# Laying out the masked queries of the row maxima by query instead of by head, in an attention and mixture-of-experts kernel

## The chip, the cores and the metric

One core of one Trainium2 chip runs the whole program. The metric is the device time of one execution in microseconds (us). A profile of one further execution, taken by the hardware profiler, shows every instruction of every engine: PE (TensorE matmuls), PEld (TensorE weight loads), DVE (VectorE), ACT (ScalarE), POOL (GpSimd), SP (SyncE, here a DMA queue).

## The reference, cut to what matters

The input is 16 sequences of 512 tokens with 128 features; there are 16 heads of 8 features. A layer norm is followed by attention with relative positions, a residual, and a mixture-of-experts layer.

```python
content = einsum('bhqd,bhkd->bhqk', q, k)
relative = einsum('bhqd,qkd->bhqk', q, rel_k[clip(k - q, -128, 128) + 128])
w = softmax((content + relative) / sqrt(8), axis=-1)
out = einsum('bhqk,bhkd->bhqd', w, v) + einsum('bhqk,qkd->bhqd', w, rel_v[...])
```

Softmax needs the maximum of each row of scores (one row for each sequence, head and query, over 512 keys). The kernel computes approximate scores in f16 ahead of the real ones, only to take these maxima, and the change touches only that part.

## The kernel before, in words

The sequences are handled in eight pairs. A **turn** handles one pair in 128 **slots** (`turn` at lines 887, 1122 and 1535, one for each engine, each an order written out by hand; engines meet through semaphores). In every slot, PE does three things in a row, and does some others at fixed slots:

1. `scores` (line 813): the real scores of one slot into one of two PSUM banks `sc`. A slot belongs to a block of 128 queries by 128 keys. Is the block **near** the diagonal (10 of 16 blocks, 80 of 128 slots), four matmuls with 128 columns (line 827) and eight with 64 columns (line 833) are issued, each with its own weights; is it **far** (48 slots), one matmul with 512 columns (line 824). PE waits here until ACT has done the exponential of the slot before the last.
2. `natural` (line 794): the approximate scores of the *next* pair, for 8 queries in all 16 heads at once, that is 128 rows. Two matmuls go into one of two PSUM banks `mix`: line 810 with the weights `lq` (a view of the tile `Qb`, the masked queries) and 512 key columns, and line 811 with the weights `le` (a view of `Qn`) and 256 or 384 columns of the relative table. DVE's `row_max` (line 1347, instruction at 1353) then reduces that bank to one column of maxima, and frees the bank.
3. `values` (line 836), every second slot: two steps of the product of the exponentials with the values of an earlier tile, in f32 (lines 852 and 859).

ACT does one exponential per slot (`exponentials`, line 1101), frees the `sc` bank with it, and in 64 of the 128 slots also one instruction of `by_head` (line 1078, instruction at 1086). `by_head` builds `Qb`: for each head h it multiplies the queries of all heads (`qp`, 128 partitions by 256 elements) by a column of zeros and ones, `hmask[:, h]`, so that only the 8 partitions of head h stay. Sixteen such instructions make one of the two tiles `Qb[0]`, `Qb[1]`, which holds 32 queries x 8 groups x 16 heads in f16. They are spread over four stretches of 16 slots, whose first slots are 1, 10, 6 and 14 within the four quarters of the turn (`BY_HEAD`, line 1937): slots 1 to 16, 42 to 57, 70 to 85 and 110 to 125. PE waits for a finished tile (`qb_done`, line 803) once in 32 slots, and ACT waits before it overwrites one (`nat_ps`, line 1083).

Ahead of the turns stands a **prologue**. There the row maxima of the first pair are computed with nothing else to do for PE but a few projections. Its first tile `Qb[0]` is made by both engines: heads 0 to 3 on ACT (line 1150), heads 4 to 15 on DVE (12 instructions, line 1328), which PE awaits through `qb_dve` (line 800). After the turns come the shared expert and the routed experts, which do not use `Qb`.

In the memory of one partition, a tile `Qb` lies head after head within a group, and query after query within a head, `"p (e h q) -> p e h q"`: group `e` has stride 512 elements, head `h` 32, query `q` 1. The weights of one `natural` step are one query index of all groups and heads, so their 128 columns lie 32 elements (64 bytes) apart. One `by_head` instruction writes eight runs of 32 adjacent elements. `Qn`, which comes by DMA, has the same form as `Qb`.

Of the kernel before, what the change touches and what calls it, by code (L numbers as in the profile page):

```python
# [37 lines left out]
ACT = mybir.ActivationFunctionType  # L38
ALU = mybir.AluOpType
# [3 lines left out]
H, HD = 16, 8  # L43
# [18 lines left out]
NE8 = 8  # L62
# [17 lines left out]
def attention(nc, out, x, Wq, bq, Wk, bk, Wv, bv, Wo, bo, rel_k, rel_v, w_router, gate_up, down, w_gate, w_up, w_down):  # L80
# [19 lines left out]
    with outer:  # L100
        def osb(name, shape, dt):
            return outer.enter_context(nc.sbuf_tensor(name, shape, dt))

        ident = osb("ident", [P, P], F32)
        sgu = osb("sgu", [P, 2 * F], F32)
        sdn = osb("sdn", [P, 2, D], F32)
        ones = osb("ones", [P, P], F32)
        iota_e = osb("iota_e", [P, E], F32)
        owner = osb("owner", [P, E], F32)
        WE = osb("WE", [P, E, 2 * F + 2 * D], F32)  # L110
        c15 = osb("c15", [P, NT], F32)

        moe_sem = {n: outer.enter_context(nc.semaphore(n)) for n in MOE_SEMS.split()}
        with ctx:
            attention_phase(nc, ctx, locals())
# [22 lines left out]
def attention_phase(nc, ctx, a):  # L138
# [7 lines left out]
    def sb(name, shape, dt=F32):  # L146
        return ctx.enter_context(nc.sbuf_tensor(name, shape, dt))
# [25 lines left out]
    hmask = sb("hmask", [P, H])  # L173
# [13 lines left out]
    we32 = WE[:].rearrange("p e n -> p (e n)")  # L187
    we16 = we32.bitcast(F16)
    n16 = NE8 * H * 32
    Qb = [we16[:, n16 * r:n16 * (r + 1)].rearrange("p (e h q) -> p e h q", e=NE8, h=H) for r in range(2)]  # L190
    Qn = [we16[:, n16 * (2 + r):n16 * (3 + r)].rearrange("p (e h k) -> p e h k", e=NE8, h=H) for r in range(2)]
    kn = [we16[:, 4 * n16 + 2 * S * r:4 * n16 + 2 * S * (r + 1)] for r in range(2)]
    at = (4 * n16 + 4 * S) // 2
# [12 lines left out]
    qp = [sb(f"qp{r}", [P, NE8, NT, 16], F16) for r in range(2)]  # L206
# [98 lines left out]
    def at_least(eng, name, value):  # L305

        if not (isinstance(value, int) and value <= 0):
            eng.wait_ge(s[name] if isinstance(name, str) else name, value)
# [87 lines left out]
    def _(sp):  # L396
# [40 lines left out]
        def load_wt():  # L437

            for u in range(NU):
                for t, (_, kp) in enumerate(TERMS):  # L440
                    r = u * len(TERMS) + t
                    c = OFF0 - WT_0 - u
                    sp.dma_start(Wt[r:ROWS_REL:NU * len(TERMS), 0:WT_W], rpart[kp][:, c:c + WT_W]).then_inc(s["wt_ld"], 16)
# [21 lines left out]
        def store_q(n, b2):  # L465
            c = 2 * n + b2
            sp.wait_ge(s["qsplit"], 3 * c + 3)
            for tm, (qpart, _) in enumerate(TERMS):
                sp.dma_start(qt_d[bass.ds(c * H, H), HD * tm:HD * tm + HD, :], qs[:, qpart, :]).then_inc(s["qs_st"], 16)
# [266 lines left out]
    def _(pe):  # L736
# [57 lines left out]
        def natural(n, b2, k, nat):  # L794

            c = 2 * n + b2
            if k == 0:
                pe.wait_ge(s["k_ev"], c + 1)
            if n == 0 and b2 == 0 and k == 0:
                pe.wait_ge(s["qb_dve"], 1)  # L800
            if k % 32 == 0:
                pe.wait_ge(qn_ld[k // 32], QN_LOADS * (c + 1))
                pe.wait_ge(s["qb_done"], 2 * c + k // 32 + 1)
            t, b = k // 16, k % 16
            lq = Qb[t // 2][:, :, :, 16 * (t % 2) + b].rearrange("p e h -> p (e h)")
            le = Qn[k // 32][:, :, :, k % 32].rearrange("p e h -> p (e h)")
            first, last = NEAR_BLOCKS[t]
            near = slice(NEAR_OUT[t], NEAR_OUT[t] + P * (last - first))
            x0 = WN_0 - P * t - b + P * first
            nc.tensor.matmul(nat[:], lq, kn[b2][:, KEYS_AT[t]:KEYS_AT[t] + S], start=True, stop=False, skip_group_check=True)  # L810
            nc.tensor.matmul(nat[:, near], le, Wn[:, x0:x0 + P * (last - first)], start=False, stop=True, skip_group_check=True).then_inc(s["nat_ps"], 1)  # L811
# [75 lines left out]
        def turn(i, prev, nxt, nxt2):  # L887
            for slot in range(SLOTS):
                scores(i, slot)
                if nxt:  # L890
                    wait_for_bank(pe, ("row max", slot), i, prev, nxt, nxt2)
                    natural(i + 1, slot // 64, slot % 64, bank("row max", slot))
                for half in range(2):
                    if (nxt2 if half else nxt) and slot - 64 * half in PREPARE_PE:
                        job = ("prepare", half, PREPARE_PE[slot - 64 * half])
                        wait_for_bank(pe, job, i, prev, nxt, nxt2)
                        prep(i + 1 + half, 1 - half, job[2], bank(*job))
                if slot % 2 == 1:
                    for earlier in (slot - 1, slot):
                        if slot >= 8:  # L900
                            values(i, slot // 8 - 1, earlier % 8)
                        elif prev:
                            values(i - 1, 15, earlier)
                for half in range(2):
                    if (prev or half == 0) and slot - FINISH[half] in FINISH_PE[half]:
                        job = ("finish", half, FINISH_PE[half][slot - FINISH[half]])
                        wait_for_bank(pe, job, i, prev, nxt, nxt2)
                        finish(i - half, half, job[2], bank(*job))
# [14 lines left out]
        for k in range(128):  # L923
            if k == 2:
                late_weights()
            at_least(pe, "mx_done", k - 3)
            natural(0, k // 64, k % 64, (*mix, *sc)[k % 4])
            if k in PROLOGUE_PE[0]:
                prologue(0, 1, PROLOGUE_PE[0][k], pv[0])
            if k in PROLOGUE_PE[1]:  # L930
                prologue(1, 0, PROLOGUE_PE[1][k], pv[1])
# [98 lines left out]
    def _(act):  # L1030
# [47 lines left out]
        def by_head(n, b2, half, heads):  # L1078

            c = 2 * n + b2  # L1080
            if heads[0] == 0:
                act.wait_ge(s["qsplit"], 3 * c + 2)
                at_least(act, "nat_ps", 64 * (c - 1) + 32 * (half + 1))
            src = qp[b2][:, :, 2 * half:2 * half + 2, :]
            for h in heads:
                ins = nc.scalar.activation(Qb[half][:, :, h, :].rearrange("p e (t b) -> p e t b", t=2), src, ACT.Copy, scale=hmask[:, h:h + 1])  # L1086
            if heads[-1] == H - 1 or (n == 0 and b2 == 0 and half == 0):
                ins.then_inc(s["qb_done"], 1)

# [32 lines left out]
        def turn(i, prev, nxt, nxt2):  # L1122
            for slot in range(SLOTS):
                exponentials(i, slot)
                if slot % 32 in OUTPUTS_AT:
                    which = OUTPUTS_AT.index(slot % 32)
                    if slot > 32:
                        outputs(i, slot // 32 - 1, which)
                    elif prev:
                        outputs(i - 1, NT - 1, which)  # L1130
                for half in range(2):
                    if (nxt2 if half else nxt) and slot - 64 * half in prep_at:
                        step = prep_at[slot - 64 * half]
                        prep(i + 1 + half, 1 - half, step, bank("prepare", half, min(step, 2)))

                head = slot % 32 - BY_HEAD[slot // 32]
                if 0 <= head < H:
                    ahead = slot // 32 + 1
                    if ahead < 4 and nxt:
                        by_head(i + 1, ahead // 2, ahead % 2, (head,))  # L1140
                    if ahead == 4 and nxt2:
                        by_head(i + 2, 0, 0, (head,))
                for half in range(2):
                    if (prev or half == 0) and slot - FINISH[half] in finish_at[half]:
                        finish(i - half, half, finish_at[half][slot - FINISH[half]], bank("finish", half, 1))

        prep(0, 0, 1, mix[0])
        for step in range(2, 7):
            prep(0, 0, step, sc[1])
        by_head(0, 0, 0, range(ACT_HEADS))  # L1150
        for step in range(2):
            prep(0, 1, step, pv[0])
# [70 lines left out]
    def _(dve):  # L1223
# [101 lines left out]
        nc.vector.tensor_copy(qp[0][:], qs[:, 0, :].rearrange("p (t e b) -> p e t b", t=NT, e=NE8)).then_inc(s["qsplit"], 1)  # L1325
        dve.wait_ge(s["qsplit"], 2)
        for h in range(ACT_HEADS, H):
            ins = nc.vector.tensor_scalar(Qb[0][:, :, h, :].rearrange("p e (t b) -> p e t b", t=2), qp[0][:, :, 0:2, :], hmask[:, h:h + 1], None, ALU.mult)
        ins.then_inc(s["qb_dve"], 1)
        for step in range(2):  # L1330
            prep(0, 1, step)
# [654 lines left out]
```

## Time and profile before

| | |
|---|---|
| median of 3 runs | 1703.26 us (1699.73 to 1704.12) |
| profiled execution, its own time | 1707.08 us |
| span from its first to its last instruction | 1704.7 us |
| mean granted TensorE clock | 0.982 |
| busy: PE | 1589.8 us (93%) in 25474 matmuls |
| busy: PEld | 1145.2 us (67%) |
| busy: DVE | 1255.6 us (74%) |
| busy: ACT | 1106.0 us (65%) |
| busy: POOL | 531.8 us (31%) |
| chain of work that ended last | PE 71%, DVE 15%, "issue" 5%, POOL 5%, SP's queue 3%, DMA 1%, ACT 1% |

How to read it: busy time is the union of an engine's instruction spans, as a share of the span. A matmul's span holds its whole passage through the array, so successive matmuls overlap, and the distance between two starts tells more than a duration. The chain of work is followed back from the last instruction: at each step to what released it, or to the instruction before it on its engine. The turns run from about 120 us to about 1445 us; seven of the eight compute row maxima for a next pair.

### The profile page before, as it was taken

How to read it: one execution, taken by the hardware profiler on the slowest of the kernel's cores; microseconds unless marked ns; L12 is line 12 of the kernel's file. 1: busy time of each engine (PE TensorE's matmuls, PEld its weight loads, DVE VectorE, ACT ScalarE, POOL GpSimd, SP SyncE). 2: the span in 40 equal slices, each digit the busy share in tenths (PEclk: the TensorE clock that was granted, in tenths of full speed). 3: DMA queues.
4: the chain of work that ended last, by engine and by line, in shares of the span. 5: the costliest groups of instructions: out<-in, count | busy, mean ns of one | idle time of the engine just before them, and what ended most of it. 6: DMA issues, size and time to landing. Idle time of an engine off the chain costs nothing.

```text
span 1704.7 us, 62053 instructions
## 1 busy us (share of the span) xinstructions
PE 1589.8 (93%) x25474; PEld 1145.2 (67%) x25474; DVE 1255.6 (74%) x3520; ACT 1106.0 (65%) x2053; POOL 531.8 (31%) x1090
## 2 busy tenths in 40 slices
PE   5789999999999999999999999999999998997993
PEld 2346667676767766776677667766776776556992
DVE  7996668787878787878787878787878234642996
ACT  4437767766776667676767676767665775335882
POOL 5523031323232313231323133222202012564467
PEclk9999999999999999999999999999999999998997
DMA  3478855775464446544644464446333672424551
GB/s 91 130 195 227 165 166 93 185 155 148 94 147 93 127 85 143 110 126 85 145 103 117 97 146 100 112 106 141 83 62 84 131 193 62 129 87 128 154 171 52
DMA packets 489115, 211.72 MB, mean 124 GB/s; under 512 B 330663, under 2 KB 462436, under 8 KB 488832
## 3 DMA queue, kind: packets, MB, share of 16 engines
q1 hardware_dynamic: 474112, 165.74, 43.5%
q0 software_dynamic: 14720, 42.03, 7.2%
q8 instruction: 200, 3.28, 0.8%
q14 instruction: 83, 0.68, 0.1%
HBM read 105.73 MB, written 102.85 MB: 122 GB/s over the span
## 4 chain that ended last, share of the span: by engine, by line
PE 71%; DVE 15%; issue 5%; POOL 5%; SPq 3%; DMA 1%; ACT 1%; ACTq 0%; POOLq 0%; DVEq 0%
PE pv L852 14%; PE mix L810 12%; PE sc L827 9%; DVE mx L1353 8%; PE sc L833 8%; PE rel L859 7%; PE mix L811 6%; PE sc L824 4%; POOL ysh_d L1878 3%; PE sc L1006 3%; DVE oS L1379 2%; PE mix L869 1%; PE mix L750 1%; PE mix L755 1%; SPq L581 1%
## 5 line engine op out<-in xcount | busy, mean ns | idle before, releaser
L1101 ACT ACTIVATE w<-sc,escale 128x512 f32<-128x512 f32 x1024 | 686.7, 686 | 393.9 <-PE sc L833 244.2
L1353 DVE TENSOR_REDUCE mx<-mix 128x1 f32<-128x512 f32 x960 | 646.3, 685 | 230.6 <-PE mix L811 220.7
L810 PE MATMUL mix<-WE 128*128 128x512 f16 x960 | 392.9, 409 | 26.7 <-DVE mx L1353 18.4
L852 PE MATMUL pv<-w,shared_part 128*9 128x128 f32 x8192 | 379.6, 274 | 0.2 <-issue 0.2
L811 PE MATMUL mix<-Wn,WE 128*128 128x256 f16 (+1 forms) x960 | 288.7, 301 | 0.0
L852 PEld LDWEIGHTS pv<-w,shared_part 128*9 128x9 f32 x8192 | 174.0, 90 | 146.7 <-issue 131.5
L1086 ACT ACTIVATE WE<-qp,hmask 128x256 f16<-128x256 f16 x500 | 244.3, 501 | 24.7 <-PE sc L811 24.7
L833 PE MATMUL sc<-shared_part,Wt 96*128 96x64 f16 x5120 | 258.7, 192 | 0.4 <-issue 0.4
L859 PE MATMUL rel<-w,shared_part 128*32 128x128 f32 x5120 | 258.2, 273 | 0.1
L827 PE MATMUL sc<-shared_part 104*128 104x128 f16 x2560 | 251.5, 220 | 2.1 <-DVE mx L1353 1.8
L827 PEld LDWEIGHTS sc<-shared_part 104*128 104x128 f16 x2560 | 169.6, 98 | 95.8 <-issue 46.4
L833 PEld LDWEIGHTS sc<-shared_part,Wt 96*128 96x128 f16 x5120 | 213.3, 97 | 0.5 <-issue 0.5
L810 PEld LDWEIGHTS mix<-WE 128*128 128x128 f16 x960 | 139.4, 145 | 73.0 <-DVE mx L1353 56.0
L811 PEld LDWEIGHTS mix<-Wn,WE 128*128 128x128 f16 x960 | 153.2, 160 | 20.7 <-issue 1.3
L859 PEld LDWEIGHTS rel<-w,shared_part 128*32 128x32 f32 x5120 | 153.9, 110 | 0.5 <-issue 0.4
L1826 POOL DMA_INDIRECT xs_d<-xs,spot_u x64 | 66.1, 1033 | 274.6 <-PE sc L824 143.8
L824 PE MATMUL sc<-shared_part 104*128 104x512 f16 x384 | 145.7, 386 | 1.4 <-ACT w L1101 1.4
L130 POOL TENSOR_TENSOR rtmp<-rstd 128x4 f32<-128x4 f32 x138 | 29.1, 211 | 345.6 <-DVE rstd L124 338.4
L1897 POOL DMA_INDIRECT out_dram<-shared_part,oidx x80 | 81.1, 1014 | 64.1 <-PE rel L1015 32.6
L1006 PE MATMUL sc<-shared_part 128*128 128x128 f32 x640 | 87.9, 281 | 9.6 <-DVE shared_part L1624 6.7
L1006 PEld LDWEIGHTS sc<-shared_part 128*128 128x128 f32 x640 | 80.1, 197 | 11.0 <-issue 7.0
L1753 POOL CAST qs<-WE 128x512 f16<-128x512 f32 x15 | 9.1, 609 | 242.2 <-ACT WE L1040 242.2
(248 smaller groups left out, 1953.0 us busy)
## 6 DMA issues: line engine op xcount, KB each, us to landing
qm_d<-ks POOLq DMA_DIRECT2D x48, 512.0 KB, 4.8
shared_part<-qm_d SPq DMA_DIRECT2D x32, 768.0 KB
kt_d<-ks SPq DMA_DIRECT2D x48, 256.0 KB
shared_part<-kt_d SPq DMA_DIRECT2D x128, 96.0 KB
xs_d<-zrow SPq DMA_DIRECT2D x5, 2056.0 KB, 10.1
vs_d<-vst SPq DMA_DIRECT2D x16, 576.0 KB
shared_part<-vs_d SPq DMA_DIRECT2D x32, 288.0 KB
orl_d<-rel_s SPq DMA_DIRECT2D x512, 8.0 KB
```

The costliest lines, as they stand in the source:

```text
L810: nc.tensor.matmul(nat[:], lq, kn[b2][:, KEYS_AT[t]:KEYS_AT[t] + S], start=True, stop=False, skip_group_check=True)
L811: nc.tensor.matmul(nat[:, near], le, Wn[:, x0:x0 + P * (last - first)], start=False, stop=True, skip_group_check=True).then_inc(s["nat_ps" ...
L824: mm = nc.tensor.matmul(bank[:], KC[j][:, b2, q8, 1, :], qc[:, q8], start=True, stop=True, skip_group_check=True)
L827: nc.tensor.matmul(bank[:, P * g:P * g + P], KC[j][:, b2, g, 0, :], qc[:, g, :, 32 * q8:32 * q8 + 32], start=(g == 0), stop=False, skip_gr ...
L833: mm = nc.tensor.matmul(view[:, :, b, :], Wt[:, x0:x0 + P], qt[:, :, NB * q8 + b, :], start=False, stop=(b == NB - 1), skip_group_check=True)
L852: mm = nc.tensor.matmul(pv[b2][32 * g:32 * g + 9, P * hh:P * hh + P], VC[j][:, b2, 0 if near else 1, h, :], wt[:, :, b2, h, :], start=(j = ...
L859: mm = nc.tensor.matmul(rel[k // 4][32 * q32:32 * q32 + 32, P * (k % 4):P * (k % 4) + P], lv, wt[:, q32, :, :, NU * k:NU * k + NU], start= ...
L1006: mm = nc.tensor.matmul(gu[n % 2][:, c, :], we[n % RING][:, P * c:P * c + P], sT[n % 2], start=True, stop=True)
L1086: ins = nc.scalar.activation(Qb[half][:, :, h, :].rearrange("p e (t b) -> p e t b", t=2), src, ACT.Copy, scale=hmask[:, h:h + 1])
L1101: nc.scalar.activation(weights, products, ACT.Exp, scale=escale[:, 0:1]).then_inc(s["exp_done"], 1)
L1353: nc.vector.tensor_reduce(mx[:, k:k + 1], nat[:], AX.X, ALU.max).then_inc(s["mx_done"], 1)
L1897: pool.indirect_dma_start(out.rearrange("b s d -> (b s) d"), bass.IndirectOffsetOnAxis(ap=oidx[g % 2][:, k0 + k:k0 + k + 1], axis=0), og[g ...
```

## The change

The two tiles `Qb` get another order of their dimensions in the same memory: query outermost, then group, then head. The 128 weight columns of one `natural` step are then adjacent elements. What writes the tiles is rewritten to the same places by name: one `by_head` instruction now writes 256 elements of which each lies 16 elements (32 bytes) from the next group's and 128 elements (256 bytes) from the next query's, with no two adjacent. The order in which an instruction walks through its source (group, then query) is kept, and so is the number of elements. `Qn` and its weights `le` keep the old layout. No instruction, wait or DMA is added, removed or moved.

```diff
-    Qb = [we16[:, n16 * r:n16 * (r + 1)].rearrange("p (e h q) -> p e h q", e=NE8, h=H) for r in range(2)]
+    Qb = [we16[:, n16 * r:n16 * (r + 1)].rearrange("p (q e h) -> p q e h", e=NE8, h=H) for r in range(2)]
...
-            lq = Qb[t // 2][:, :, :, 16 * (t % 2) + b].rearrange("p e h -> p (e h)")
+            lq = Qb[t // 2][:, 16 * (t % 2) + b].rearrange("p e h -> p (e h)")
...
-                ins = nc.scalar.activation(Qb[half][:, :, h, :].rearrange("p e (t b) -> p e t b", t=2), src, ACT.Copy, scale=hmask[:, h:h + 1])
+                ins = nc.scalar.activation(Qb[half][:, :, :, h].rearrange("p (t b) e -> p e t b", t=2), src, ACT.Copy, scale=hmask[:, h:h + 1])
...
-            ins = nc.vector.tensor_scalar(Qb[0][:, :, h, :].rearrange("p e (t b) -> p e t b", t=2), qp[0][:, :, 0:2, :], hmask[:, h:h + 1], None, ALU.mult)
+            ins = nc.vector.tensor_scalar(Qb[0][:, :, :, h].rearrange("p (t b) e -> p e t b", t=2), qp[0][:, :, 0:2, :], hmask[:, h:h + 1], None, ALU.mult)
```

The first hunk is at lines 187 to 190, the second at line 805, the third in `by_head` (line 1086, ACT), the fourth in the prologue of DVE (line 1328).

## Rows read from the trace of the kernel before

**Rows 1.** The chain of work by line, window 200 to 1320 us: the turns.

```profile
by line: PE pv L852 17.8%; PE mix L810 16.3%; PE sc L827 11.9%; PE sc L833 10.4%; PE mix L811 8.8%; PE rel L859 8.7%; DVE mx L1353 6.4%; PE sc L824 5.2%; DVE oS L1379 2.2%; issue 1.7%; PE mix L869 1.3%; PE mix L755 1.2%; PE mix L884 1.0%; P
```

**Rows 2.** Groups by line and shape: weight loads (busy us, mean ns, idle before).

```profile
L833 PEld LDWEIGHTS sc<-shared_part,Wt 96*128 96x128 f16 x5120 | 213.3, 97 | 0.5 <-issue 0.5
...
L810 PEld LDWEIGHTS mix<-WE 128*128 128x128 f16 x960 | 139.4, 145 | 73.0 <-DVE mx L1353 56.0 <-issue 8.1
...
L879 PEld LDWEIGHTS mix<-oh,tri 128*128 128x128 f16 x16 | 1.5, 97 | 3.4 <-issue 3.0
```

**Rows 3.** Groups by line and shape: the matmuls of line 810.

```profile
L810 PE MATMUL mix<-WE 128*128 128x512 f16 x960 | 392.9, 409 | 26.7 <-DVE mx L1353 18.4 <-DVE vst L1275 7.2
```

**Rows 4.** One line's instructions, line 810: durations in ns, min/median/max.

```profile
L810 PE MATMUL mix<-WE x960: 378/415/634, 26.7 to 1318.3; 128*128 128x512 f16 x192
```

**Rows 5.** The chain in order of time, near slots with near values (start us, us).

```profile
579.98 0.33 PE sc L827 x4
580.31 0.24 PE sc L833 x8
580.55 0.25 PE mix L810
...
582.83 0.33 PE sc L827 x4
```

**Rows 6.** The timeline of PE, far slots (start us, us).

```profile
548.43 0.38 PE L810 MATMUL mix<-WE 128*128 128x512 f16 x1
548.65 0.27 PE L811 MATMUL mix<-Wn,WE 128*128 128x256 f16 x1
```

**Rows 7.** The chain in order of time, near slots with far values.

```profile
560.65 0.33 PE sc L827 x4
...
562.97 0.33 PE sc L827 x4
```

**Rows 8.** Groups by line and shape: the row maxima on DVE.

```profile
L1353 DVE TENSOR_REDUCE mx<-mix 128x1 f32<-128x512 f32 x960 | 646.3, 685 | 230.6 <-PE mix L811 220.7 <-DVE ms L1361 0.3
```

**Rows 9.** Groups by line and shape: by_head's instruction, and one of ACT's with adjacent output.

```profile
L1086 ACT ACTIVATE WE<-qp,hmask 128x256 f16<-128x256 f16 x500 | 244.3, 501 | 24.7 <-PE sc L811 24.7
...
L1050 ACT ACTIVATE WE<-WE,kb 128x256 f16<-128x256 f32 x16 | 8.1, 508 | 0.0
```

**Rows 10.** Groups by line and shape: POOL's f16 copies of 128 elements.

```profile
L1771 POOL COPY ks<-qs 128x128 f16<-128x128 f16 x128 | 43.5, 493 | 5.6 <-POOL ks L1767 5.6
...
L1736 POOL CAST ones<-ones 128x128 f16<-128x128 f32 x1 | 0.3, 279 | 0.0
```

**Rows 11.** Busy time of ACT in one turn's four by_head stretches (length, busy, instructions).

```profile
462.90:487.10 24.20, 18.87 (x38) 1.00 0.67 123
517.70:539.90 22.20, 15.92 (x33) 1.00 0.39 60
553.60:577.70 24.10, 20.35 (x42) 1.00 0.44 114
610.20:630.70 20.50, 16.48 (x34) 1.00 0.44 88
```

**Rows 12.** The timeline of ACT in the prologue: sixteen by_head instructions.

```profile
37.91 6.47 ACT L1086 ACTIVATE WE<-qp,hmask 128x256 f16<-128x256 f16 x16
```

**Rows 13.** The timeline of ACT in a by_head stretch: exponential and by_head in turn.

```profile
562.25 0.67 ACT L1101 ACTIVATE w<-sc,escale 128x512 f32<-128x512 f32 x1
562.82 0.50 ACT L1086 ACTIVATE WE<-qp,hmask 128x256 f16<-128x256 f16 x1
```

**Rows 14.** The chain in order of time: from DVE's twelve instructions to PE's start.

```profile
19.24 2.44 DVE WE L1328 x12
...
26.71 0.62 PE mix L810
```

**Rows 15.** Groups by line and shape: DVE copies of 512 and 128 elements.

```profile
L1367 DVE COPY rel_s<-rel 128x512 f32<-128x512 f32 x64 | 43.5, 681 | 9.3 <-PE rel L859 8.0 <-PE pv L852 1.3
...
L1468 DVE COPY counted<-mix 128x128 f32<-128x128 f32 x16 | 4.5, 284 | 2.2 <-PE mix L880 2.2
```

## The prediction, made before the changed kernel was built or run

> **What bounds the kernel now.** First I read the chain of waits over the turns: the sum of its PE lines is over eight tenths, DVE's row maxima hold 6.4%, and ACT does not appear among the first lines [rows 1]. So a nanosecond of PE counts in most slots, one of ACT in none as long as ACT stays behind. Then I read what line 810 costs. Its weight load takes 145 ns, while loads of adjacent f16 columns take 97 [rows 2]. The load from `oh` is the fair comparison, since it too fills 128 rows and 128 columns: the number of rows is not what makes 145, the 64 byte step is. Next, what of these 48 ns reaches the path. The matmul of line 810 takes 378 ns at best, 415 in the median and 409 in the mean [rows 3, 4], so up to 31 ns of each stand still. The order of time tells where. In a near slot, where a matmul of 64 columns stands ahead that cannot cover a long load, line 810 holds the chain for 0.25 us, until line 811 starts [rows 5]; in a far slot, after a matmul of 512 columns, line 811 starts 0.22 us after it [rows 6]. Last I looked for the room ACT has, since it pays for the new layout: over the four by_head stretches of a turn it is busy for 71.6 of 91.0 us [rows 11].
>
> **The change part by part.**
>
> *Weight loads of line 810, 1024 of them.* With adjacent columns I take 97 ns. That is covered where the loads ahead of it are: line 833's own loads of 97 ns stand before matmuls that follow each other at 0.03 us (eight in 0.24 us of chain, [rows 5]). So a near slot falls from 0.25 to the 0.22 of the far slot; with the mean of 409 against 378 as a check I take 0.035 us. There are 5120 / 8 = 640 near slots [rows 2], of which 7/8 have a row maximum: 560. One in ten I leave to DVE, whose lines have about that share of the chain: 0.035 x 560 x 0.9 = 17.6 us. Where PE comes from a wait (26.7 us in all ahead of these matmuls, [rows 3]), the whole 48 ns show; I take some two dozen such starts on the path: 1.2 us. Together **-19 us**. Bounds: nothing at all, and 960 x 31 ns = 30 us if every one counted [rows 3, 4]. The load of line 811 stays strided, and lies under line 810's 512 columns.
>
> *The 128 row maxima of the prologue* lie behind DVE (0.69 us each, [rows 8]) and I give them nothing; without DVE as cover the 48 ns would be worth 6 us.
>
> *ACT's 500 by_head instructions.* The count of elements stays, but each of 256 now lands alone, 256 bytes from the one before. No row shows ACT doing that. Runs of 32 elements cost nothing today: 501 ns against 508 for an adjacent output [rows 9], so the lower bound is 0; a gain is excluded, as nothing is left out. The upper bound comes from POOL, which needs 493 ns for 128 f16 elements one by one, 8 bytes apart, and 279 for 128 adjacent ones [rows 10]: 1.67 ns for each element, 0.43 us for 256. Nearest is the weight load, the one row in which 2 byte elements stand alone 64 bytes apart: 48 ns for 128 columns would be 0.10 us for 256, and its ratio of 145 to 97 would be 0.25 us on 501 ns. I take the middle of these two, **+0.17 us** for each.
>
> What of it shows? ACT does an exponential every 0.57 us when by_head follows [rows 13] and a by_head every 0.40 (16 in 6.47 us, [rows 12]), so 0.97 us for a slot, and 1.14 with the price. PE's near slots last 1.43 us with near values (2.85 for two, [rows 5]) and 1.16 with far values (2.32 for two, [rows 7]); less 0.03 they stay above or touch it: 1.40 and 1.13. On the average of a stretch, 64 x 0.17 = 10.9 us must fit into 91.0 - 71.6 = 19.4 us of idle time, less the 2 us by which PE gets faster there [rows 11]. They fit. Bunching doesn't: in the 16 slots a turn at 1.13, and in the third stretch, where ACT also evacuates a projection and has only 3.75 us idle, some exponentials come late, and PE, which waits for the one before the last, stands. I put 0.6 us a turn on that, **+4 us**. If the price is 0 this is 0; at 0.43 us it is the first rival. by_head's own reader waits once in 32 slots, and the stretch ends two slots or more ahead of it, so that wait stays covered.
>
> *DVE's 12 instructions in the prologue* run at 2.44 / 12 = 0.20 us for 256 elements [rows 14], though other copies need (681 - 284) / 384 = 1.03 ns for each element [rows 15]. So two elements go at once today, which scattered outputs will hardly allow: +0.13 us each at one element a step, +0.40 at half of that pace. They stand in the chain ahead of PE's first row maximum, with nothing beside them: +1.6 to +4.8 us, I take **+2.5**. ACT's 68 in the prologue have the whole of DVE's row maxima beside them: off the path.
>
> *Sum:* -19 + 4 + 2.5 = -12.5 us. The profiled execution took 1707.1 us, 3.8 over the median of the runs shown; against it that is 1694.6, and against the median of 1703.3, which I predict for, 1690.8, so **1691 us**.
>
> The Trainium skill (SBUF — State Buffer, section "Door 1: The DMA port swizzle", note on cachelines) says that consecutive accesses run at full rate only within one line of 16 bytes, and that each access to a new line pays. No row here shows ACT's side of it. By it every one of by_head's elements would pay, as each lies on a line of its own, so by the page the sum would not come to 1686 us (the second rival), but to the forecast or the first rival.
>
> **The rivals.**
>
> *ACT becomes the bound.* At POOL's price of 0.43 us a by_head slot needs 1.40 us of ACT, as much as PE's slowest slots and 0.27 more than the others. A turn's stretches then need 64 x 0.43 = 27.5 us where 17 are idle, or 21 if one counts that an ACT instruction starts 0.1 us before its forerunner has ended (0.50 us long, one every 0.40, [rows 9, 12]): 6 to 10 us over in each of nearly seven turns, +40 to +68, of which the lower end is nearer, as its count is the finer. With -19 and +4.8: about +31 us, 1734 us. It decides from a price of about 0.27 us on (17 us over 64). For it: each element alone, and only 3.75 us idle in the third stretch. Against it: it takes a price above the weight load's.
>
> *ACT writes for nothing.* The price is 0, as for runs of 32: -19 + 1.6 gives 1686 us.
>
> *The gain goes into DVE's waits.* DVE is next to be late: if the row maxima (0.69 us each) take over, half of the 19 us are lost, and -9.5 + 6.5 gives 1700 us. Against it: DVE now waits 220.7 us for line 811 [rows 8], against 56 in which line 810's load waits for DVE [rows 2].
>
> *The load gets no shorter.* Then only the costs stay: +6.5, 1710 us. Against it: 97 ns for the load of line 879.
>
> The Trainium skill (TensorE: Matmul & The Clock Gate, section "LDWEIGHTS (loading the stationary operand)") makes a load's time its number of columns over 1.2 GHz, 107 ns as an estimate for 128, whatever their step; that is this last rival's rule. The trace disagrees, with 145 and 97 ns for equal columns, so it gets a small chance.
>
> **How the numbers follow.** The forecast, a price of up to 0.27 us with most of the gain kept: 0.45, its own range 1687 to 1700 us. ACT for nothing: 0.20. ACT the bound: 0.22. The gain in DVE's waits: 0.09. The load no shorter: 0.04. The range takes the forecast, the free write and the lower half of ACT as the bound: 1683 to 1738 us. A difference of 0.3%, 5 us, is about what a measurement of this kernel can tell from none. Faster by more than that: 0.42 of the forecast's 0.45 and the 0.20, so 0.61 with rounding. Slower: 0.22 and 0.04, less 0.01 for a price just past the point of balance: 0.25. The rest, 0.14, is the same.
>
> **What would show it.** Line 810's load at 97 ns, its matmul at 378 to 385 in the mean, and line 811 starting 0.22 us after it in near slots, would show the first step right. Line 1086 at 0.67 us in the mean would show the price; at 0.50 it was free; over 0.77, ACT is the bound, and the chain would then hold lines 1101 and 1086, and PE's loads of line 827 would wait for ACT. Line 1328 tells the prologue: 12 instructions in 4.0 to 7.2 us instead of 2.44, and PE's first row maximum later by as much. The prediction is wrong if by_head lasts longer than 0.77 us, or if line 810's load stays near 145 ns.

## The result, and the profile after

The change makes the kernel slower by 11%: 1896.67 us (1890.93 to 1900.65) against 1704.20 us (1699.73 to 1706.96) of the kernel before, eight runs each, a ratio of 1.1131 with the interval 1.1112 to 1.1150. That is far outside the predicted range of 1683 to 1738 us. The profiled execution took 1892.08 us, with a span of 1890.4 us.

The page of the changed kernel, its busy times, and the chain of work that ended last, by engine and by line:

```profile
PE 1607.7 (85%) x25474; PEld 1102.3 (58%) x25474; DVE 1268.3 (67%) x3520; ACT 1468.5 (78%) x2053; POOL 538.8 (29%) x1090
ACT 42%; PE 33%; DVE 9%; issue 7%; POOL 4%; SPq 3%; DMA 1%; ACTq 0%; POOLq 0%; DVEq 0%
ACT WE L1086 28%; ACT w L1101 11%; PE pv L852 6%; DVE mx L1353 5%; PE mix L810 4%; PE sc L824 3%; PE sc L827 3%; PE sc L1006 3%; POOL ysh_d L1878 3%; PE mix L811 3%; PE rel L859 3%; PE sc L833 3%; DVE oS L1379 1%; PE pv L1015 1%; PE rel L1015 1%
```

ACT had 1% of the chain before and has 42% now, and the line that heads it, 1086, is by_head's. ACT is busy for 1468.5 us instead of 1106.0. PE's busy time rose a little, from 1589.8 to 1607.7 us, but its share of the chain fell from 71% to 33%: it waits. The groups by line and shape say how long each instruction lasts and what it waits for:

```profile
L1101 ACT ACTIVATE w<-sc,escale 128x512 f32<-128x512 f32 x1024 | 788.5, 787 | 255.6 <-PE sc L824 127.9 <-PE sc L833 125.2 <-issue 0.3
L1086 ACT ACTIVATE WE<-qp,hmask 128x256 f16<-128x256 f16 x500 | 701.8, 1468 | 8.4 <-PE sc L811 8.4
L1353 DVE TENSOR_REDUCE mx<-mix 128x1 f32<-128x512 f32 x960 | 647.6, 685 | 377.3 <-PE mix L811 371.9 <-DVE ms L1361 0.3
L810 PE MATMUL mix<-WE 128*128 128x512 f16 x960 | 372.0, 388 | 25.5 <-DVE vst L1275 12.8 <-DVE mx L1353 10.2
L827 PE MATMUL sc<-shared_part 104*128 104x128 f16 x2560 | 254.6, 222 | 113.2 <-ACT w L1101 110.1 <-DVE mx L1353 1.9
L827 PEld LDWEIGHTS sc<-shared_part 104*128 104x128 f16 x2560 | 159.1, 98 | 247.1 <-ACT w L1101 194.4 <-issue 35.8 <-DVE mx L1353 2.2
L810 PEld LDWEIGHTS mix<-WE 128*128 128x128 f16 x960 | 94.2, 98 | 65.8 <-DVE mx L1353 40.9 <-issue 16.8
L1328 DVE TENSOR_SCALAR WE<-qp,hmask 128x256 f16<-128x256 f16 x12 | 7.0, 938 | 0.0
```

The part meant for PE is there: line 810's load takes 98 ns instead of 145 [rows 2], its matmul 388 instead of 409 in the mean [rows 3]. The other part is by_head: 1468 ns instead of 501 [rows 9], 500 times. DVE's row maxima last as long as before, but wait 371.9 us for line 811 where it was 220.7 [rows 8], since PE itself comes late: line 827 waits 110.1 us for ACT's exponentials. PE's own pace is not the cause: the mean granted clock is 0.968 instead of 0.982, but line 827's matmuls last 222 ns where they lasted 220.

*In the turns.* The timeline of ACT in a by_head stretch (start, duration) now has a slot of 1.74 us, from 645.23 to 646.97, where the prediction had read 0.97 from [rows 12, 13]:

```profile
645.23 0.93 ACT L1101 ACTIVATE w<-sc,escale 128x512 f32<-128x512 f32 x1
646.05 1.43 ACT L1086 ACTIVATE WE<-qp,hmask 128x256 f16<-128x256 f16 x1
646.97 0.94 ACT L1101 ACTIVATE w<-sc,escale 128x512 f32<-128x512 f32 x1
```

No gap is left. The four stretches of one turn (length, ACT's busy time, instructions) answer to [rows 11]:

```profile
537.00:567.00 30.00, 30.00 (x38) 1.00 0.58 104
596.60:623.80 27.20, 27.20 (x33) 1.00 0.23 37
636.40:667.80 31.40, 31.40 (x43) 1.00 0.39 104
699.30:728.70 29.40, 28.43 (x33) 0.96 0.28 62
```

They take 118.0 us instead of 91.0, and ACT is busy in 117.0 of them instead of 71.6: ACT bounds these stretches. The kernel has 27 such stretches in the turns (500 by_heads less 68 of the prologue, in sixteens), 6.75 times four, so as an estimate from this one turn they cost 27.0 x 6.75 = +182 us. Where the turns begin and end is told by the exponentials, of which this view has the durations (min/median/max, ns) and the first and last start, before and after:

```profile
L1101 ACT ACTIVATE w<-sc,escale x1024: 667/687/722, 120.4 to 1444.2; 128x512 f32<-128x512 f32 x171
```

```profile
L1101 ACT ACTIVATE w<-sc,escale x1024: 662/692/1026, 145.6 to 1632.1; 128x512 f32<-128x512 f32 x171
```

The turns became 163 us longer, so outside the stretches some 19 us came back. The cheaper loads of line 810 are the smaller part of these: in the kernel below that has the new writes but the old loads, the exponentials run from 146.5 to 1638.2 us, 168 us longer than before, so about 14 us come back without them. Where those come from stays open.

*In the prologue.* Ahead of the turns lie 25 us more, and behind them 2 us fewer; with the 163 that is the difference of the two profiled spans, 185.7 us (the medians lie 192.5 us apart). The chain in order of time (start, duration):

```profile
19.19 7.04 DVE WE L1328 x12
...
27.20 2.96 DVE var L121
...
33.15 0.58 PE mix L810
...
44.28 8.71 ACT WE L1086 x8
53.17 9.61 ACT WE L1086 x8
...
86.94 4.94 ACT WE L1086 x5
...
93.62 11.78 ACT WE L1086 x10
```

PE's first row maximum starts at 33.15 us instead of 26.71 [rows 14]: 4.6 us are DVE's twelve instructions, 7.04 us instead of 2.44, and 2.4 us are line 121, a small DVE instruction that took 0.56 us before and 2.96 now; smaller pieces around them are shorter by 0.5 us. The other 19 us are ACT's: sixteen by_heads in a row take 18.59 us, as the timeline below shows, instead of 6.47 [rows 12], and the tile they fill is awaited by PE.

```profile
44.19 18.59 ACT L1086 ACTIVATE WE<-qp,hmask 128x256 f16<-128x256 f16 x16
```

DVE's row maxima then have to wait for PE (in brackets, in us), where no such wait was longer than 0.37 us before:

```profile
66.12 0.69 DVE L1353 TENSOR_REDUCE mx<-sc 128x1 f32<-128x512 f32 x1 [7.02 <-PE sc L811]
...
108.64 0.69 DVE L1353 TENSOR_REDUCE mx<-mix 128x1 f32<-128x512 f32 x1 [13.13 <-PE mix L811]
```

So a by_head costs 18.59 / 16 = 1.16 us instead of 0.40: +0.76 us, or 3.0 ns for each of its 256 elements.

### The profile page after: what moved, and what is told of

The parts are those of the page before. It is cut to its first block, busy times and chain, and to the rows that moved or that the text cites. A ratio compares the mean times of both kernels' runs of the same rounds, so it can differ in the third digit from the quotient of the medians.

```text
span 1890.4 us, 62053 instructions
## 1 busy us (share of the span) xinstructions
PE 1607.7 (85%) x25474; PEld 1102.3 (58%) x25474; DVE 1268.3 (67%) x3520; ACT 1468.5 (78%) x2053; POOL 538.8 (29%) x1090
## 4 chain that ended last, share of the span: by engine, by line
ACT 42%; PE 33%; DVE 9%; issue 7%; POOL 4%; SPq 3%; DMA 1%; ACTq 0%; POOLq 0%; DVEq 0%
ACT WE L1086 28%; ACT w L1101 11%; PE pv L852 6%; DVE mx L1353 5%; PE mix L810 4%; PE sc L824 3%; PE sc L827 3%; PE sc L1006 3%; POOL ysh_d L1878 3%; PE mix L811 3%; PE rel L859 3%; PE sc L833 3%; DVE oS L1379 1%; PE pv L1015 1%; PE rel L1015 1%
## 5 line engine op out<-in xcount | busy, mean ns | idle before, releaser
L1101 ACT ACTIVATE w<-sc,escale 128x512 f32<-128x512 f32 x1024 | 788.5, 787 | 255.6 <-PE sc L824 127.9
L1353 DVE TENSOR_REDUCE mx<-mix 128x1 f32<-128x512 f32 x960 | 647.6, 685 | 377.3 <-PE mix L811 371.9
L1086 ACT ACTIVATE WE<-qp,hmask 128x256 f16<-128x256 f16 x500 | 701.8, 1468 | 8.4 <-PE sc L811 8.4
L810 PE MATMUL mix<-WE 128*128 128x512 f16 x960 | 372.0, 388 | 25.5 <-DVE vst L1275 12.8
L827 PE MATMUL sc<-shared_part 104*128 104x128 f16 x2560 | 254.6, 222 | 113.2 <-ACT w L1101 110.1
L827 PEld LDWEIGHTS sc<-shared_part 104*128 104x128 f16 x2560 | 159.1, 98 | 247.1 <-ACT w L1101 194.4
L811 PEld LDWEIGHTS mix<-Wn,WE 128*128 128x128 f16 x960 | 138.3, 144 | 35.7 <-issue 2.0
L810 PEld LDWEIGHTS mix<-WE 128*128 128x128 f16 x960 | 94.2, 98 | 65.8 <-DVE mx L1353 40.9
```

The lines of the kernel that those rows point to most:

```text
L827: nc.tensor.matmul(bank[:, P * g:P * g + P], KC[j][:, b2, g, 0, :], qc[:, g, :, 32 * q8:32 * q8 + 32], start=(g == 0), stop=False, skip_gr ...
L1086: ins = nc.scalar.activation(Qb[half][:, :, :, h].rearrange("p (t b) e -> p e t b", t=2), src, ACT.Copy, scale=hmask[:, h:h + 1])
L1101: nc.scalar.activation(weights, products, ACT.Exp, scale=escale[:, 0:1]).then_inc(s["exp_done"], 1)
L1353: nc.vector.tensor_reduce(mx[:, k:k + 1], nat[:], AX.X, ALU.max).then_inc(s["mx_done"], 1)
```

## The experiments

The question was what on ACT costs these 0.76 us: the hop of 256 bytes, the lone element, the width of 2 bytes, or something that PE does at the same time. Line numbers in most of these kernels lie one or two further. Each ratio is against runs of the kernel before on the same chip.

**Each side alone.** The first kernel lets only PE read by query, the second only ACT and DVE write by query:

```diff
+    Qr = [we16[:, n16 * r:n16 * (r + 1)].rearrange("p (q e h) -> p q e h", e=NE8, h=H) for r in range(2)]
...
-            lq = Qb[t // 2][:, :, :, 16 * (t % 2) + b].rearrange("p e h -> p (e h)")
+            lq = Qr[t // 2][:, 16 * (t % 2) + b].rearrange("p e h -> p (e h)")
```

> PE reads the weights of line 810 as 128 adjacent columns, while by_head writes the tile as before, so the maxima are those of other numbers. Theory, the two halves add: line 810's load 97 ns, its matmul 380 to 385 ns in the mean, line 1086 at 501 ns, and the whole 15 to 20 us faster than before (1684 to 1690 us). Rival, the gain is lost to DVE's row maxima or was never on the path: loads at 97 ns, but within 5 us of before. Rival, PE's reads and ACT's writes disturb each other: line 1086 rises here too, over 550 ns.

The second has the change's writes, and reads `lq` through a view in the order of before:

```diff
+    Qr = [we16[:, n16 * r:n16 * (r + 1)].rearrange("p (e h q) -> p e h q", e=NE8, h=H) for r in range(2)]
...
-            lq = Qb[t // 2][:, 16 * (t % 2) + b].rearrange("p e h -> p (e h)")
+            lq = Qr[t // 2][:, :, :, 16 * (t % 2) + b].rearrange("p e h -> p (e h)")
```

> by_head writes element by element as after the change, while PE reads the weights 64 bytes apart as before, so the maxima are those of other numbers. Theory, the price is ACT's alone: line 1086 at 1440 ns, the exponential behind it 0.25 us longer, line 810 at 409 to 417 ns, and the whole 5 to 20 us over the changed kernel (1900 to 1917 us). Rival, by_head is long only because PE reads adjacent columns of the other tile at the same time: line 1086 falls under 1000 ns and the whole under 1800 us.

Reading alone: 1687.66 us, ratio 0.9904 (0.9879 to 0.9929). Writing alone: 1903.12 us, 1.1155 (1.1129 to 1.1181). The groups by line and shape, of the first kernel and then of the second:

```profile
L811 PEld LDWEIGHTS mix<-WE 128*128 128x128 f16 x960 | 93.7, 98 | 73.2 <-DVE mx L1354 56.0 <-issue 8.0
L1087 ACT ACTIVATE WE<-qp,hmask 128x256 f16<-128x256 f16 x500 | 244.8, 501 | 23.1 <-PE sc L812 23.1
```

```profile
L811 PEld LDWEIGHTS mix<-WE 128*128 128x128 f16 x960 | 139.8, 146 | 62.2 <-DVE mx L1354 37.9 <-issue 16.6
L1087 ACT ACTIVATE WE<-qp,hmask 128x256 f16<-128x256 f16 x500 | 702.8, 1469 | 9.0 <-PE sc L812 9.0
```

The two sides are independent: the load is 98 ns whoever writes, by_head 1469 ns whoever reads. PE's side by itself gives 16 us by the ratio and 18 by the medians, where the prediction had 19. With ACT as the bound the same load is worth less: 4 us by the ratios (1.1155 against 1.1131), whose intervals overlap, and 5 us in the length of the turns.

**Runs of 4 and of 8 queries.** A layout in between keeps a few queries side by side, so that ACT writes runs of 8 or 16 bytes, still 256 elements for each head, and PE's columns lie 8 or 16 bytes apart (the source is walked in the same order, and DVE's twelve instructions follow the layout; both are left out here):

```diff
-    Qb = [we16[:, n16 * r:n16 * (r + 1)].rearrange("p (q e h) -> p q e h", e=NE8, h=H) for r in range(2)]
+    RUN = 4
+    Qb = [we16[:, n16 * r:n16 * (r + 1)].rearrange("p (x e h y) -> p x e h y", e=NE8, h=H, y=RUN) for r in range(2)]
...
+            lq = Qb[t // 2][:, (16 * (t % 2) + b) // RUN, :, :, b % RUN].rearrange("p e h -> p (e h)")
...
+                ins = nc.scalar.activation(Qb[half][:, :, :, h, :].rearrange("p x e y -> p e x y"), src, ACT.Copy, scale=hmask[:, h:h + 1])
```

> The tile in runs of 4 queries: by_head writes 4 adjacent elements (8 bytes) at a time, PE's columns lie 8 bytes apart. Theory, what costs is the element written alone: a run of 4 costs ACT a quarter of the 1.0 us or less, line 1086 at 500 to 750 ns. The load of line 810 lies between 97 and 145 ns; if two columns to a line of 16 bytes are enough for PE, 97 to 110 ns and the whole 1685 to 1692 us. Rival, the hop of 256 bytes and more costs, whatever stands between two hops: 64 hops instead of 256, as the theory. Rival, any step over one element slows the load in full: 145 ns, and the whole within 5 us of before.

> The tile in runs of 8 queries: by_head writes 8 adjacent elements (16 bytes) at a time, PE's columns lie 16 bytes apart, each in a line of its own. Theory: line 1086 at 500 to 620 ns; the load of line 810 is slow again, 130 to 145 ns, since each column is in its own line, and the whole 1695 to 1705 us. Rival, a load's time grows with the step in bytes: 110 to 125 ns, 1690 to 1697 us.

Runs of 4: 1693.45 us, ratio 0.9923 (0.9898 to 0.9949). Runs of 8: 1707.02 us, 1.0006 (0.9992 to 1.0020). The groups of the two kernels:

```profile
L811 PEld LDWEIGHTS mix<-WE 128*128 128x128 f16 x960 | 108.9, 113 | 76.2 <-DVE mx L1354 60.6 <-issue 6.9
L1087 ACT ACTIVATE WE<-qp,hmask 128x256 f16<-128x256 f16 x500 | 244.8, 501 | 24.7 <-PE sc L812 24.7
```

```profile
L811 PEld LDWEIGHTS mix<-WE 128*128 128x128 f16 x960 | 138.6, 144 | 67.0 <-DVE mx L1354 51.4 <-issue 6.9
```

ACT pays nothing for 64 runs of 8 bytes. PE's load is at its full price with one column in 16 bytes (144 ns), and near its lowest with two (113 ns). The 113 ns lie a little over the expected 97 to 110, and both times 1.5 to 2 us over their ranges.

**Runs of 2.** The theory at this point was that each separate place costs 3 ns whatever its width; its rival, that only a write narrower than 4 bytes costs. With `RUN = 2` the two part.

> The tile in runs of 2 queries: by_head writes 2 adjacent elements (4 bytes) at a time, PE's columns lie 4 bytes apart. Theory, each separate place costs about 3 ns whatever its width: 128 places instead of 256, line 1086 at 850 to 1000 ns, and the whole 1715 to 1770 us. Rival, only a write narrower than 4 bytes costs: line 1086 at 500 ns, line 810's load at 97 to 113 ns, and the whole 1685 to 1694 us.

Measured: 1687.85 us, ratio 0.9903 (0.9871 to 0.9936).

```profile
L811 PEld LDWEIGHTS mix<-WE 128*128 128x128 f16 x960 | 94.0, 98 | 76.7 <-DVE mx L1354 58.9 <-issue 8.8
L1087 ACT ACTIVATE WE<-qp,hmask 128x256 f16<-128x256 f16 x500 | 250.6, 514 | 24.6 <-PE sc L812 24.6
```

by_head writes to 128 places and takes 514 ns: my theory fell, the rival stood. DVE's twelve instructions take 2.52 us in this kernel, about what they took before, but line 121 takes 2.67 us, nearly as after the change; the last section comes back to that.

**Is it the hop?** In the changed kernel the walk hops by 256 bytes, a power of two. One kernel pads each query by 8 unused elements, so that the hop is 272 bytes; another walks through the groups first, so that the writes lie 32 bytes apart and the reads 128:

```diff
+    nb = n16 + 256
+    nq = NE8 * H + 8
+    Qb = [we16[:, nb * r:nb * r + 32 * nq].rearrange("p (q w) -> p q w", w=nq)[:, :, 0:NE8 * H].rearrange("p q (e h) -> p q e h", e=NE8) for r in range(2)]
```

> As after the change, but with 8 unused elements behind each query, so that by_head steps by 272 bytes instead of 256 and PE's 128 columns stay adjacent. Theory, the element written alone costs wherever the next one lies: line 1086 stays at 1400 to 1480 ns, the whole at 1885 to 1905 us. Rival, steps of a power of two meet in one part of the memory: line 1086 under 900 ns and the whole under 1730 us.

```diff
-            src = qp[b2][:, :, 2 * half:2 * half + 2, :]
+            srcq = qp[b2][:, :, 2 * half:2 * half + 2, :].rearrange("p e t b -> p e (t b)").rearrange("p e q -> p q e")
...
-                ins = nc.scalar.activation(Qb[half][:, :, :, h].rearrange("p (t b) e -> p e t b", t=2), src, ACT.Copy, scale=hmask[:, h:h + 1])
+                ins = nc.scalar.activation(Qb[half][:, :, :, h], srcq, ACT.Copy, scale=hmask[:, h:h + 1])
```

> As after the change, but ACT's by_head walks groups innermost: successive elements are written 32 bytes apart and read 128 bytes apart, each alone. Theory: the step does not matter, 1400 ns or more for line 1086 (more if reading alone costs as well), the whole at 1885 us or above. Rival, far steps are what costs: line 1086 under 1000 ns, the whole under 1800 us.

Padded: 1894.27 us, ratio 1.1120 (1.1081 to 1.1159). Groups first: 1878.54 us, 1.1031 (1.1002 to 1.1059). by_head in the two kernels:

```profile
L1088 ACT ACTIVATE WE<-qp,hmask 128x256 f16<-128x256 f16 x500 | 702.8, 1470 | 9.0 <-PE sc L813 9.0
```

```profile
L1086 ACT ACTIVATE WE<-qp,hmask 128x256 f16<-128x256 f16 x500 | 682.2, 1425 | 10.7 <-PE sc L811 10.7
```

Neither the size of the hop nor its being a power of two makes the price: 1470 and 1425 ns. With the groups first the whole came out 6.5 us below the expected bound of 1885.

**Lone reads instead of lone writes.** With the order query, head, group, the columns stay adjacent and by_head writes runs of 8 groups (16 bytes), but reads each element alone, 128 bytes apart. `Qn` and the store of the maxima follow the new order of rows.

```diff
-    Qb = [we16[:, n16 * r:n16 * (r + 1)].rearrange("p (q e h) -> p q e h", e=NE8, h=H) for r in range(2)]
-    Qn = [we16[:, n16 * (2 + r):n16 * (3 + r)].rearrange("p (e h k) -> p e h k", e=NE8, h=H) for r in range(2)]
+    Qb = [we16[:, n16 * r:n16 * (r + 1)].rearrange("p (q h e) -> p q h e", e=NE8, h=H) for r in range(2)]
+    Qn = [we16[:, n16 * (2 + r):n16 * (3 + r)].rearrange("p (h e k) -> p e h k", e=NE8, h=H) for r in range(2)]
...
+                ins = nc.scalar.activation(Qb[half][:, :, h, :], src, ACT.Copy, scale=hmask[:, h:h + 1])
```

> Query outermost, then head, then group (the rows of the maxima change their order with it): by_head writes 8 adjacent elements, 16 bytes, at a time and PE's 128 columns are adjacent, but ACT has to read each element alone, 128 bytes from the one before. Theory, only writing alone costs: line 1086 at 500 to 560 ns, line 810's load at 97 ns, the whole 1684 to 1690 us, as with the read side alone. Rival, a lone read costs ACT as much as a lone write: line 1086 over 1000 ns and the whole over 1780 us.

Measured: 1694.59 us, ratio 0.9947 (0.9925 to 0.9968). Its group, and its sixteen by_heads in the prologue's timeline:

```profile
L1086 ACT ACTIVATE WE<-qp,hmask 128x256 f16<-128x256 f16 x500 | 366.1, 744 | 19.6 <-PE sc L811 19.6
...
39.67 10.14 ACT L1086 ACTIVATE WE<-qp,hmask 128x256 f16<-128x256 f16 x16
```

10.14 / 16 = 0.63 us each, +0.23 us: a lone read costs 0.9 ns, a third of a lone write, so this fell between the two expectations. It is also a test of the prediction's sum. At a price of 0.23 us, below the 0.27 from which ACT was to be the bound, the kernel is faster, though only half as much as with a free write. Most of the other half is lost ahead of the turns: the first exponential starts at 127.0 us, against 122.3 with runs of 2.

**What makes a write dear: width, or being alone?** One kernel writes pairs again, but the tile starts one element later, so that each pair lies in two words of 4 bytes. Another reads and writes the pairs as single f32 words, each written alone:

```diff
+    RUN = 2
+    Qb = [we16[:, n16 * r + 1:n16 * (r + 1) + 1].rearrange("p (x e h y) -> p x e h y", e=NE8, h=H, y=RUN) for r in range(2)]
```

> Runs of 2 queries as in the run of 4 byte pairs, but the tile begins one element later, so that each pair lies across two words of 4 bytes. Theory, a word of 4 bytes written in part costs, each time: 256 half words, line 1086 back at 1300 to 1480 ns, the whole 1870 to 1905 us. Rival, what counts is that two elements of a run are adjacent, wherever they start: line 1086 at 500 to 530 ns, the whole under 1695 us.

```diff
+    Qw = [we32[:, n16 // 2 * r:n16 // 2 * (r + 1)].rearrange("p (x e h) -> p x e h", e=NE8, h=H) for r in range(2)]
...
+                ins = nc.scalar.activation(Qw[half][:, :, :, h].rearrange("p x e -> p e x"), src, ACT.Copy, scale=hmask[:, h:h + 1])
```

> by_head treats each pair of f16 queries as one f32 number (times zero or one): 128 elements of 4 bytes, each written alone, 128 in place of 256. Theory, a whole word alone is free: line 1086 at 380 to 420 ns (the 128 element copies of ACT take 259 to 272, the half of 216 ns element time leaves 390 to 400), the whole as with pairs, 1683 to 1690 us. Rival, an element written alone costs about 3 ns whatever its width, and pairs were free as they are adjacent: line 1086 at 700 ns or more.

Straddling pairs: 1719.23 us, ratio 1.0091 (1.0074 to 1.0108). Lone words: 1688.30 us, 0.9909 (0.9892 to 0.9927). by_head's group and its sixteen in the prologue's timeline, of the first and of the second:

```profile
L1087 ACT ACTIVATE WE<-qp,hmask 128x256 f16<-128x256 f16 x500 | 486.8, 1011 | 16.3 <-PE sc L812 16.3
...
42.20 11.71 ACT L1087 ACTIVATE WE<-qp,hmask 128x256 f16<-128x256 f16 x16
```

```profile
L1088 ACT ACTIVATE WE<-qp,hmask 128x128 f32<-128x128 f32 x500 | 242.8, 510 | 25.7 <-PE sc L813 25.7
...
40.62 4.88 ACT L1088 ACTIVATE WE<-qp,hmask 128x128 f32<-128x128 f32 x16
```

A lone word of 4 bytes at a hop of 256 bytes costs nothing that shows: 4.88 / 16 = 0.31 us for 128 of them. No run writes 128 adjacent words; an estimate for them, from 0.40 us for 256 elements [rows 12] and 0.57 for the 512 of an exponential [rows 13], is 0.40 - 0.17 / 2, between 0.31 and 0.32 us. A single instruction still lasts 510 ns in the mean, over the expected 380 to 420, but the next one starts before it ends.

The same pairs shifted by 2 bytes cost 11.71 / 16 = 0.73 us in the mean, 0.33 more than when they fill whole words. So what is paid for is a word that is filled in part, not being alone. Neither expectation of the shifted pairs' size held, though, and the mean hides two prices. The timeline of ACT in a turn, from head 3's by_head to head 5's (start, duration):

```profile
135.11 1.41 ACT L1087 ACTIVATE WE<-qp,hmask 128x256 f16<-128x256 f16 x1
136.03 0.91 ACT L1102 ACTIVATE w<-sc,escale 128x512 f32<-128x512 f32 x1
136.85 0.84 ACT L1087 ACTIVATE WE<-qp,hmask 128x256 f16<-128x256 f16 x1
137.44 0.68 ACT L1102 ACTIVATE w<-sc,escale 128x512 f32<-128x512 f32 x1
138.02 0.86 ACT L1087 ACTIVATE WE<-qp,hmask 128x256 f16<-128x256 f16 x1
```

A slot takes 1.74 us with head 3, as in the changed kernel, and 1.17 with head 4, against 0.97 before: 0.77 and 0.20 us for 128 pairs each. Every fourth head is dear: in this stretch by_head lasts 1.41, 1.47 and 1.49 us for heads 3, 7 and 11 and 0.84 to 0.86 for the others. Counted from the start of the tile, the pairs of heads 3, 7, 11 and 15 start 14 bytes into a line of 16 (2 + 4 x 3 for head 3) and reach into the next line; those of the other heads lie within one line. So two half words in two lines cost as much as two lone elements, and two neighbours in one line far less. One estimate holds for all of these: 1.16 us / 256 = 4.5 ns for a lone element, and (11.71 - 4 x 1.16) / 12 = 0.59 us, 4.6 ns for each of 128 pairs, in the cheaper heads. By it a by_head lasts as long as its partly written places need, or its usual 0.40 us if that is longer, and the 3.0 ns from above are what shows of the 4.5 beyond these 0.40 us. This reading was not put to a test of its own.

**The better version.** Runs of 2 and of 4 once more, side by side on one chip:

> Runs of 2 queries once more, for the interval: 1684 to 1690 us, ratio 0.988 to 0.993. If the tile's place or chance made the first result, over 1695 us.

> Runs of 4 queries once more, beside runs of 2 on one chip. Its load of line 810 takes 113 ns against 98 and its matmul 383 against 382, so the two should agree within 3 us; if the 15 ns of the load show on the path in 560 slots, it is 5 us or more behind.

Runs of 2: 1688.83 us, ratio 0.9904 (0.9888 to 0.9921). Runs of 4: 1687.09 us, 0.9897 (0.9880 to 0.9913). The intervals overlap, so the two can't be told apart; both beat the kernel before by 1%, and the change by 11%. The page and the groups of the version with runs of 4:

```profile
PE 1568.8 (93%) x25474; PEld 1117.4 (66%) x25474; DVE 1252.4 (74%) x3520; ACT 1106.0 (66%) x2053; POOL 533.9 (32%) x1090
...
L811 PEld LDWEIGHTS mix<-WE 128*128 128x128 f16 x960 | 108.8, 113 | 72.9 <-DVE mx L1354 57.2 <-issue 6.8
```

ACT's busy time is what it was before, and PE's is 21 us less.

## Why the prediction was wrong

*The loads of line 810* went as said. The load is 98 ns for 97, the matmul 388 in the mean where 378 to 385 was to show the step right, and line 811 starts 0.22 us after line 810 in near slots, as the timeline of PE (start, duration) shows beside [rows 5]:

```profile
608.84 0.38 PE L810 MATMUL mix<-WE 128*128 128x512 f16 x1
609.06 0.27 PE L811 MATMUL mix<-Wn,WE 128*128 128x256 f16 x1
```

The reading side alone measures -16 to -18 us, against -19 in the sum, and it gains them where the prediction had them: its exponentials run from 120.1 to 1424.1 us, so the turns are 20 us shorter and the prologue is as long as before.

*The price of by_head* is the term that was mis-sized: 0.17 us taken, 0.76 measured. Not only the value but the upper bound was too low, 0.43 us from POOL's copies [rows 10]. The value came from the nearest row, the weight load, where 2 byte elements stand alone: but there PE reads, and here ACT writes, and the two behave differently. At a step of 4 bytes or more PE's load grows with the step up to one column in 16 bytes; ACT's write is about as dear at 32 bytes as at 272, and dear only where it fills part of a word. An element's cost on one engine did not bound the same pattern on another.

*What follows from the price* was built rightly in the main. Put 0.76 into the formula of the rival in which ACT becomes the bound: 64 x 0.76 = 48.6 us must go where 21 are free, 27.6 us over; the stretches became 27.0 us longer. The point from which it decides, 0.27 us, was only bracketed: at 0.23 (lone reads) the kernel is still faster, and at a mean of 0.33 (straddling pairs, a mix of 0.20 and 0.77) the turns are as long as before (130.2 to 1454.9 us) and the prologue, 10 us longer, makes it slower. Two things in that formula did not hold: it kept the -19 us of the loads in full, of which about 5 are left once ACT is the bound, and some 14 us that it did not have came back instead, which is luck. And the rival's own time of 1734 us rested on the same bound of 0.43, so the direction lay in a case with a chance of 0.22 and its time outside the range.

*The prologue* failed in two steps. ACT's 68 by_heads there were put off the path, with DVE's row maxima as their cover. At 1.16 us each they outlast it: ACT's line 1086 holds 31.5% of the chain from 33 us to 146 us, DVE's row maxima stand 7.0 and 13.1 us, and the start of the turns moves by 19 us beyond DVE's part. And DVE's twelve cost 4.6 us, within the bounds of 1.6 to 4.8 but above the 2.5 taken, with 2.4 us at line 121 that no step had.

*The rule for lines.* The Trainium skill (SBUF — State Buffer, section "Door 1: The DMA port swizzle", note on cachelines) says that two hits in a line of 16 bytes are needed for the full rate. The trace has two answers. PE's weight loads agree in the main: 98 ns with columns 2 or 4 bytes apart, 144 with one column in a line, 145 at 64 bytes; with two columns in a line they take 113, 15 over the lowest. ACT's whole words do not agree: each of 128 on a line of its own costs nothing that shows. Lines matter to ACT only for words filled in part, where a pair in two lines costs as much as two lone elements. By the rule the free write (the second rival) was not to come. It did not come, but the lone words say that the lines by themselves are not why, and the time came to neither of the two cases that were left, the forecast and the first rival.

The Trainium skill (TensorE: Matmul & The Clock Gate, section "LDWEIGHTS (loading the stationary operand)") makes a load 107 ns, an estimate, for 128 columns whatever their step. The same loads, 98 to 145 ns, contradict it.

## What to carry to other kernels

A layout has a writer and a reader, and each has its own rule: here the writer needs whole 4 byte words and the reader two columns in 16 bytes, and runs of 2 or 4 elements give both, which neither end of the choice does. When an instruction's new form appears in no row, work out the price from which it takes over the bound (here 0.27 us on 501 ns) and ask whether anything excludes a higher one; a row of another engine does not. And cover counts only up to its length: 68 instructions lay off the path at 0.40 us each, and on it at 1.16.

## What the runs showed of the hardware that was not expected

- ACT writes 128 lone words of 4 bytes, 256 bytes apart, in 0.31 us, and 256 lone f16 elements in 1.16 us, at a hop of 256 or 272 bytes. For 128 pairs that straddle two words it depends on the lines of 16 bytes: a slot of 1.17 us within one line, of 1.74 across two. Lone f16 reads cost it 0.9 ns each. With both (groups first) by_head lasts 1425 ns, no longer than with lone writes: the reads hide.
- A by_head with lone writes is still running when its successor has begun, for 0.51 us (646.05 + 1.43 against 646.97) instead of 0.1 before. That exponential, whose own operands have not changed, lasts 0.93 us where a by_head is just ahead of it, and 787 ns in the mean of all instead of the 687 of the version with runs of 4.
- DVE pays for lone f16 writes too, but less: 7.04 / 12 = 0.59 us instead of 0.20 for 256 elements.
- While DVE's lone writes ran, one of POOL's four DMA issues at line 390 stood 6.87 us, where the longest took 0.77 before. POOL's next memset (1.82 us) then fell on DVE's line 121, which took 2.96 us. The other traces tie this to DVE's writes: in all eight profiles in which the twelve instructions write pieces of 2 or 4 bytes, POOL's second issue ends 0.1 us after the last of them, and line 121 takes 2.7 to 3.3 us; in the six with runs of 8 bytes or more no issue is above 0.8 us, and line 121 takes 0.55 or 0.56. So with runs of 2 PE's first row maximum starts at 28.69 us, 2 us later than with runs of 4 (26.73). What in these writes holds POOL back no run takes apart. After the change, and line 121 with runs of 2:

```profile
L390 POOL DMA_DIRECT2D Wn<-w x4: 521/649/6871, 18.7 to 26.8; - x4
```

```profile
23.03 2.67 DVE L121 TENSOR_SCALAR var<-mv 128x4 f32<-128x4 f32 x1
```
